# VectorE's order remade in an attention kernel, filler matmuls placed around the routing, and the matmuls of a second layer joined

## What was changed

- Layer 2: the high and low parts of W2 lie side by side, and one matmul of 512 columns multiplies the high activation by both; the low activation stays a matmul of 256 columns. The two 256-column halves of the PSUM bank are added by VectorE in two fused steps with the gate, and ScalarE writes gate times bias into the output tile beforehand.
- Matmuls whose result nobody reads are put at five places between the last chunk's outputs and the threshold search (10, 4, 10, 2 after each half's transposes, and 12), and those after the token lists are raised from 9 to 17, with 10 more after the first transposes of the gathered rows.
- VectorE's order: the statistics of a later chunk move from ahead of the queries to behind the third (or sixth) of 24 maxima reductions; the masked copies of the keys' low part move from the end of a batch's first chunk into the next chunk's reductions; at the start the values come before the last reductions.
- The constant rows of the stacked keys are written by ScalarE, in two parts, and no longer by GpSimd. In the last chunk the early scores come one or two slots later, and the next to last chunk's rescaling moves from GpSimd to VectorE.

The diff, cut to its core:

```diff
         routing.close()
-        w2s = [sb(f"w2s{i}", [P, MT * D], f32r) for i in range(2)]
+        w2s = sb("w2s", [P, 2, MT * D], f32r)
         xt = [sb(f"xt{i}", [P, KD, CAP], f32r) for i in range(2)]
...
                                ACT.Copy, scale=LIFT).then_inc(spread_ready, 1)
+            def constant_keys(first, end):
+                act.activation(ks[96:128, first:end, :].rearrange("p a c -> p (a c)"),
+                               sq[96:128, 0:6, :].rearrange("p a c -> p (a c)")[:, first * 3 * P:end * 3 * P],
+                               ACT.Copy).then_inc(ks_const, 1)
             act.wait_ge(first_in, 16 * FIRST_LOADS)
...
             norm_turned(FIRST_TURNED)
             queries()
+            act.wait_ge(ks_const_in, 16)
+            constant_keys(0, 2)
             act.wait_ge(qlo_ready, KD)
...
             tally.next(misc_full[1])
             project_values(OB)
+            constant_keys(2, NPAIR)
+            maxima(m_stacked[0:1])
             act.wait_ge(late_in, 16 * LATE_LOADS)
             act.activation(cb[:, :], osb[:, 0, :, :].rearrange("p q c -> p (q c)")[:, 0:B_ALL],
                            ACT.Copy)
-            maxima(m_stacked[0:1])
             for t in range(TPC):
...
                             project_values()
                     if has["spread"]:
-                        if slot == 1:
+                        if slot == 2:
                             tally.wait(q_stacked, 16 * 12 * NCH)
                             exponents(0, EARLY)
-                        if slot == 4:
+                        if slot == 6:
                             take_spread(0)
                             take_spread(2)
-                        if slot == 6:
+                        if slot == 8:
                             take_spread(4)
...
                     tally.next(w2_in, 16)
                 n = MT * D // PIECES
-                act.activation(w2s[0][:, i * n:(i + 1) * n], w2raw[:, i * n:(i + 1) * n],
+                act.activation(w2s[:, 0, i * n:(i + 1) * n], w2raw[:, i * n:(i + 1) * n],
                                ACT.Copy).then_inc(w2hi_ready, 1)
+            def gate_b2(n):
+                if n == 0:
+                    tally.next(list_kept)
+                    tally.next(b2_in, 16)
+                act.activation(y[:, n, :], b2c[:, :], ACT.Copy, scale=gate_now[:, n:n + 1])\
+                   .then_inc(b2_gated, 1)
...
                     if 3 <= k < 3 + PIECES:
                         split_w2(k - 3)
+                    if k >= 2 * MT - ST // 2:
+                        for n in (0, 1):
+                            gate_b2(2 * (k - (2 * MT - ST // 2)) + n)
                 if has_next:
...
             maxima()
             scores_for_maxima(OPENING, OPENING + len(MAXB), MAXB, FIRST_GROUPS)
-            pe.wait_ge(ks_const, 1)
+            pe.wait_ge(ks_const, 2)
...
                         maxima()
                     if has["spread"]:
-                        if slot == 3:
+                        if slot == 5:
                             turn_scores(0, 3)
-                        if slot == 5:
+                        if slot == 7:
                             turn_scores(3, 5)
             every_chunk(tally, chunk)
+            def keep_awake(n, to):
+                for i in range(n):
+                    pe.matmul(to[:, :], cb[:, B_ONES:B_ONES + P], cb[:, 0:CT], start=True, stop=True)
...
             last_outputs(3)
+            keep_awake(10, ROUTED[1])
             tally.next(x2n_ready)
...
                                         x2n[:, t, d * P:(d + 1) * P], ident)
                 last.then_inc(last_turned, 1)
+            keep_awake(4, ROUTED[1])
             tally.add(x2T_ready, KD)
             so_far(x2T_ready)
             direct_logits(ROUTED[0], range(TPC)).then_inc(routed, 1)
+            keep_awake(10, ROUTED[1])
...
                                             x2n[:, t, d * P:(d + 1) * P], ident)
                     last.then_inc(last_turned, 1)
+                keep_awake(2, ROUTED[1])
             for h in range(2):
...
                 last = direct_logits(ROUTED[1], range(TPC)[half(h)])
             last.then_inc(routed, 1)
+            keep_awake(12, ROUTE_TURNED[0])
...
                     if n % TPC == 0:
                         tally.next(hid_ready, MT)
-                    tally.wait(y_taken, tally.add(y_taken) - 2)
+                    tally.wait(y_ready, tally.add(y_ready) - 2)
                     for m in range(MT):
-                        for i, (a, b) in enumerate(SPLITS):
-                            last = pe.matmul(YB[n % 2][:, 0:D], hid[a][:, m, n * P:(n + 1) * P],
-                                             w2s[b][:, m * D:(m + 1) * D],
-                                             start=(m == 0 and i == 0), stop=(m == MT - 1 and i == 2))
+                        at_end = m == MT - 1
+                        for wide in (False, True) if at_end else (True, False):
+                            if wide:
+                                last = pe.matmul(YB[n % 2][:, :].rearrange("p (a d) -> p a d", a=2),
+                                                 hid[0][:, m, n * P:(n + 1) * P],
+                                                 w2s[:, :, m * D:(m + 1) * D],
+                                                 start=(m == 0), stop=at_end)
+                            else:
+                                pe.matmul(YB[n % 2][:, 0:D], hid[1][:, m, n * P:(n + 1) * P],
+                                          w2s[:, 0, m * D:(m + 1) * D], start=False, stop=False)
                     last.then_inc(y_full, 1)
...
             for t in range(NT):
                 list_tokens(t)
-            keep_awake(6)
+            keep_awake(6, HIDB[0])
             ranks(1, NE, 2)
-            keep_awake(9)
+            keep_awake(17, HIDB[0])
             for g in range(2):
                 turn_x(g, FIRST_TURNB[g])
+            keep_awake(10, HIDB[0])
             every_expert(tally, expert)
...
                                              cf[:, C_HEAD + j:C_HEAD + j + 1], None, ALU.mult)
                 last.then_inc(kbd_ready, 1)
-                so_far(*ks_in)
-                for part, src in enumerate((khi, klo)):
-                    for s in range(2):
-                        own = cf[:, C_HALF + s:C_HALF + s + 1]
-                        dve.tensor_scalar(kst[part][:, :, s * P:(s + 1) * P],
-                                          src[:, :, 0:P].bitcast(f32), own, None, ALU.mult)
-                        for at in (0, 32):
-                            a = 2 * P + 64 * s + at
-                            last = dve.tensor_scalar(kst[part][:, :, a:a + REM],
-                                                     src[:, :, P:L2].bitcast(f32), own, None,
-                                                     ALU.mult)
-                last.then_inc(kst_ready, 1)
-                for s in ks_in:
-                    tally.add(s, 16 * 6)
+            def masked_keys(part, s):
+                if part == 0 and s == 0:
+                    so_far(*ks_in)
+                    for landed in ks_in:
+                        tally.add(landed, 16 * 6)
+                src, own = (khi, klo)[part], cf[:, C_HALF + s:C_HALF + s + 1]
+                dve.tensor_scalar(kst[part][:, :, s * P:(s + 1) * P],
+                                  src[:, :, 0:P].bitcast(f32), own, None, ALU.mult)
+                for at in (0, 32):
+                    a = 2 * P + 64 * s + at
+                    last = dve.tensor_scalar(kst[part][:, :, a:a + REM],
+                                             src[:, :, P:L2].bitcast(f32), own, None, ALU.mult)
+                if part == 1 and s == 1:
+                    last.then_inc(kst_ready, 1)
...
                 tally.add(q_stacked, 16 * 12)
-            def reduced(first, end, place_values=False, banks=MAXB, groups=GROUPS):
+            def reduced(first, end, place_values=False, banks=MAXB, groups=GROUPS, behind={}):
                 for k in range(first, end):
...
                     if place_values and k == 3:
                         values()
+                    if k in behind:
+                        behind[k]()
...
             dve.wait_ge(kst_clear, 1)
             stage_keys()
+            for part in range(2):
+                for s in range(2):
+                    masked_keys(part, s)
             queries()
...
             negated(slice(0, H // 2))
             first_statistics(1)
-            reduced(OPENING, len(FIRST_GROUPS), groups=FIRST_GROUPS)
-            negated(slice(H // 2, H))
+            reduced(OPENING, OPENING + len(MAXB), groups=FIRST_GROUPS)
             dve.wait_ge(late_in, 16 * LATE_LOADS)
...
             dve.wait_ge(vrem_const, 1)
             values()
+            reduced(OPENING + len(MAXB), len(FIRST_GROUPS), groups=FIRST_GROUPS)
+            negated(slice(H // 2, H))
             def chunk(b, g, parity, has):
-                if has["load"]:
```

(64 more changed lines are left out.)

## What the kernel has to compute

```python
# x (4, 1024, 256), context (4, 154, 256), all float32; 16 heads of 16
q, k, v = norm(x) @ Wq.T + bq, ctx @ Wk.T + bk, ctx @ Wv.T + bv
s = softmax(q . k / 4)                        # per head, over the 154 keys
x = x + (s @ v) / sqrt(sum(s * s))            # a rescaled attention output
# N = 4096 tokens, 8 experts, each takes its k = 1024 best tokens
xt = norm(x); scores = softmax(xt @ Wr); G, idx = top_k(scores.T, 1024)
h = gelu(xt[idx] @ W1 + b1)                   # 256 -> 1024
contrib = G * (h @ W2 + b2)                   # 1024 -> 256
x = x + scatter_add(contrib, idx)
```

## Baseline

| what | value |
|---|---|
| median of 3 runs (lowest to highest) | 776.2 us (775.37 to 778.92) |
| the profiled execution's own time | 780.16 us |
| its span in the trace | 778.3 us |
| TensorE (PE) busy | 704.9 us, 91% |
| VectorE (DVE) busy | 596.2 us, 77% |
| ScalarE (ACT) busy | 367.4 us, 47% |
| GpSimd (POOL) busy | 405.9 us, 52% |

### Profiler output for the unedited kernel

How to read it: one execution, slowest core, us unless ns; L and a number is a source line. 1 busy time by engine, 2 the same in 40 slices (tenths; PEclk the granted TensorE clock), 3 DMA queues, 4 the chain that set the end, 5 groups by cost and what they waited for, 6 DMA issues and landing times.

```text
span 778.3 us, 13789 instructions
## 1 busy us (share of the span) xinstructions
PE 704.9 (91%) x4488; PEld 511.2 (66%) x4489; DVE 596.2 (77%) x1299; ACT 367.4 (47%) x713; POOL 405.9 (52%) x435
## 2 busy tenths in 40 slices
PE   6799999899989989620799999999999999999996
PEld 3544445445444533510479889798897988979896
DVE  6687877878877876678796886968869688796662
ACT  2347677576757667353062351523515234152430
POOL 3254586667656576222607537285472854727215
PEclk9699999999999999655599999999999999999999
DMA  8553573548243560300305434254342543425203
GB/s 220 136 148 88 121 200 96 144 108 216 81 123 85 152 216 21 120 3 0 109 1 130 94 96 59 70 130 93 96 60 67 134 88 101 58 67 134 35 11 45
DMA packets 58697, 76.94 MB, mean 99 GB/s; under 512 B 7168, under 2 KB 46080, under 8 KB 58624
## 3 DMA queue, kind: packets, MB, share of 16 engines
q1 hardware_dynamic: 45888, 58.85, 27.4%
q0 software_dynamic: 12288, 16.79, 13.0%
q10 hardware_dynamic: 480, 0.79, 0.5%
HBM read 38.12 MB, written 16.78 MB: 71 GB/s over the span
## 4 chain that ended last, share of the span: by engine, by line
PE 77%; DVE 13%; POOL 4%; issue 3%; DMA 1%; ACT 1%; DVEq 0%; POOLq 0%; ACTq 0%
PE bank L1315 24%; PE bank L1331 23%; PE bank L1001 5%; PE bank L1020 5%; PE bank L1034 3%; PE bank L1038 3%; PE bank L1043 3%; DVE copies L1675 2%; PE bank L1294 2%; PE bank L985 2%; PE bank L972 2%; PE bank L1058 2%; DVE kst L1404 1%; DVE maxes L1436 1%; DVE bn L1367 1%
## 5 line engine op out<-in xcount | busy, mean ns | idle before, releaser
L1331 PE MATMUL bank<-w2s,hid 128*128 128x256 f32 x1536 | 192.2, 285 | 0.0
L1315 PE MATMUL bank<-xt,w1s 128*128 128x512 f32 x768 | 189.6, 402 | 1.5 <-DVE xt L1813 1.5
L1903 POOL TENSOR_TENSOR sq<-ex 128x512 f32<-128x512 f32 x128 | 140.3, 1112 | 92.2 <-ACT ex L731 91.7
L1331 PEld LDWEIGHTS bank<-w2s,hid 128*128 128x128 f32 x1536 | 187.0, 192 | 0.7
L1315 PEld LDWEIGHTS bank<-xt,w1s 128*128 128x128 f32 x768 | 143.5, 191 | 32.9 <-issue 1.9
L917 ACT ACTIVATE hact<-bank,b1c 128x512 f32<-128x512 f32 x128 | 88.2, 689 | 104.6 <-PE bank L1315 104.6
L1436 DVE TENSOR_REDUCE maxes<-bank 128x3 f32<-128x462 f32 (+1 forms) x192 | 102.4, 580 | 32.2 <-PE bank L1001 31.5
L1992 POOL TENSOR_TENSOR carrier<-carrier 128x1 f32<-128x1 f32 x72 | 31.9, 443 | 159.9 <-DVE tok_next L1790 106.0
L2012 POOL DMA_INDIRECT out_dram<-y,tok_now x64 | 105.4, 1647 | 14.4 <-issue 9.6
L1825 DVE TENSOR_TENSOR hid<-hact,hid 128x512 fp32r<-128x512 f32 x128 | 109.4, 855 | 2.2
L907 ACT ACTIVATE xt<-bank 128x512 fp32r<-128x512 f32 x32 | 19.1, 599 | 144.1 <-PE bank L1294 144.1
(11 more groups left out here) (194 smaller groups left out, 902.4 us busy)
## 6 DMA issues: line engine op xcount, KB each, us to landing
w1raw<-w_dram SPq DMA_DIRECT2D x8, 1024.0 KB, 8.1
w2raw<-w_dram SPq DMA_DIRECT2D x8, 1024.0 KB, 5.5
qs<-qhi SPq DMA_DIRECT2D x60, 128.0 KB, 3.5
ks<-kst SPq DMA_DIRECT2D x96, 48.0 KB, 2.0
xc<-x_dram SPq DMA_DIRECT2D x8, 512.0 KB, 4.0
xr<-x_dram SPq DMA_DIRECT2D x8, 512.0 KB, 5.3
out_dram<-x SPq DMA_DIRECT2D x8, 512.0 KB, 5.5
x2n_rows<-x2n SPq DMA_DIRECT2D x8, 512.0 KB, 3.4
```

Source lines behind the costliest of these rows:

```text
L1315: last = pe.matmul(HIDB[k % 4][:, :], w1s[a][:, at:at + P], xt[b][:, d, h * CT:(h + 1) * CT], start=(i == 0 and d == 0), stop=(i == 2 and ...
L1331: last = pe.matmul(YB[n % 2][:, 0:D], hid[a][:, m, n * P:(n + 1) * P], w2s[b][:, m * D:(m + 1) * D], start=(m == 0 and i == 0), stop=(m == ...
L1903: pool.tensor_tensor(sq[:, (quad % 2) * 4 + 2 * i + part, :], e, e, ALU.mult)\
```

## On the chip

Faster: a run takes 1.5% less time than it did.

The changed kernel takes 767.32 us (median of 4 runs, 766.16 to 767.57), the kernel before beside it 776.88 us (4 runs, 775.37 to 778.92). The ratio on record is 0.9846 with a 95% interval of 0.982 to 0.9871: 1.5% faster. These two medians by themselves give 0.9877, or 1.2%, and how the ratio on record was formed cannot be read from these eight runs. On a later occasion the changed kernel took 768.10 us beside 780.43 us of the kernel before, a quotient of 0.9842. So the gain lies between 9.6 and 12.3 us.

The account below looks back on a forecast made before the run. TensorE was taken to bound the experts and nearly the attention, with routing a chain of short steps at the lower clock. Terms 2.5 + 3 + 3.5 + 1 + 1.5, about 11.5 us, gave 766.0 us, 8 in 10 between 758.0 and 773.0.

Parts of the forecast that it names:

- Layer 2: Experts' layer 2: one wide matmul for two narrow ones saves some 5 ns, about 2.5 us over 512 places.
- The filler matmuls: Routing and first expert: fillers in idle gaps hold the upper clock, saving some 3 us and another 3.5 us.
- VectorE's order in the chunks: Attention chunks: two stalls, 5 us, should go; new stalls among the maxima return more than half; net 1 us.
- The start: Kernel start: statistics and values leave the path, 1.5 us.
- The term at the expert: First expert: 12 matmuls at 235 instead of 455 ns, with second transposes and gathered rows' turn, give 3.5 us.
- That fillers may delay real work: Filler places: some fillers may delay real work by a fraction, a caveat to the sum of about 11.5 us.

## Afterwards

### Why the prediction was right

The forecast was 766.0 us, and 767.32 was measured. The main cause of the gain is TensorE's own time in two places that lie wholly on the path: without the filler matmuls the kernel takes 771.42 us, and with layer 2 unjoined 771.62. The start gives nearly as much, 771.13 us when it is put back. Of the terms added up in the forecast, those for layer 2 and for the fillers had the right mechanism, one too small and one too large; the start was too small and had the wrong mechanism; and VectorE's order had the wrong sign. That 766.0 came so near is in part luck, since these errors cancel. As a gain, 10.2 us were forecast from the 776.2 us of before, and 9.6 to 12.3 us were measured.

- Layer 2, forecast 2.5 us: right in its mechanism, too small. The step read 235 ns for a matmul of 512 columns from layer 1 and 120 ns for one of 256, and so saved 5 ns wherever one takes the place of two (unrounded, 235.6 and 119.9 ns, it is 4). The period of an expert fell from 48.31 to 47.85 us, which is 7 ns for each of its 64 places; with the 512 columns split in two again, and all else as changed, it is 48.31 us. That makes 3.7 us.
- The filler matmuls, forecast 3 us in the routing and 3.5 us at the first expert: right in its mechanism. With them the granted clock from 310 to 330 us is 1.00, without them 0.55, and the last logits take 1.87 instead of 3.46 us. Taking them out costs 3.3 to 4.1 us by the medians and 4.7 us by the traces: 2.9 in the routing, its 12 transposes included, as forecast, and 1.8 from there to the first expert. The term at the expert was nearly twice what it gave, since it was sized from a trace in which the clock rose only after 12 matmuls (5.46 us); without fillers in the changed kernel it rose within them (4.47 us). In these two traces without new fillers the clock rose at different moments, and the forecast took one of them for the rule.
- VectorE's order in the chunks, forecast a net gain of 1 us: this step failed. It held that new stalls would return somewhat more than half of the 5 us that two old waits cost. They returned all or more: with the old order put back the kernel took 765.23 us against 767.32 and 768.10 (the ranges overlap), and on the old start the order made no difference (770.88 against 771.13 us). The wait of 2.57 us in each of two chunks went, but three chunks that had no such wait became 1.2 to 2.0 us longer, 4.5 us together: statistics of 1.7 us fall among reductions with three banks of slack, and in the dearest of the three masked keys of 2.5 us as well. The waits were worth less than they were long: with the clock held, chunks with them took 35.38 and 35.01 us, and 34.06 and 33.65 without them, 2.7 us for the two; only where the clock fell behind the wait were they worth 5.8 us (kernel before) to 7.1 us (old order alone put back). The forecast counted the two waits at full length and the price by a guess, where the price was to be counted over every chunk that gets the insertions.
- The start, forecast 1.5 us because statistics and values leave the path: this step failed in its mechanism, and its size was too small for want of the cause. The first score waits for the first negated maxima, and in both kernels these statistics and values come behind them (the statistics at 27.85 us before and 22.73 after); the change leaves the statistics there and puts the values earlier, not later. Putting the whole start back costs 3.0 to 3.8 us. What counted was a cast of the key constants on GpSimd, 2.75 us long, under which a pair of VectorE's steps took 2.92 us instead of 0.40. In the trace of before it showed as a busy VectorE (a pair of masked-key steps from 14.38 us on, where the three other pairs took 0.40 us), and was read as work. Behind it the first values' projection waited for VectorE, TensorE idled for 3.7 us, and the projection then ran at the lower clock, 3.75 us instead of 1.89. The first negated maxima came 2.7 us later with the constants alone put back, and 5.1 us later with the whole start; the first score came 2.4 and 4.6 us later, and with the projection's wait alone only 0.2 us.
- That fillers may delay real work, for which the forecast took back 1.3 us: not seen. They lie in idle time; behind the last ones of the routing TensorE still waits 0.64 us for GpSimd.
- The last two chunks lost 1.5 us in the traces, which the forecast did not have. The longer wait of TensorE there (3.17 us instead of 1.98, for the exponentials) fits the shifted slots of the early scores; this was not tried alone.

The Trainium skill, in "SBUF — State Buffer", section "Who interferes with whom", says that VectorE and GpSimd have a port pair in common that one instruction holds for its whole length, so that the other blocks fully, and that VectorE's tensor_scalar can be in the mode that needs it; whether these steps were in that mode no trace shows. The traces agree with the block: the blocked pair of steps is about as long as the cast (2.92 us under 2.75 us before, 2.92 under 3.08 with the constants alone put back), and in the kernel before VectorE's next step starts at 17.21 us, 0.11 us behind the cast's end.

The Trainium skill, in "TensorE: Matmul & The Clock Gate", section "Back-to-back issue gap", gives a gap of N / 2.4 + 2.5 ns at the upper clock for matmuls by themselves. As an estimate by that page, two matmuls of 256 columns in place of one of 512 would cost 2.5 ns. The runs show 7 ns (48.31 against 47.85 us for 64 places), in which a weight load per place is saved, too; the measurement decides.

### What to carry to other kernels

Size an insertion into a pipelined loop by every trip that receives it, not only by the trip whose wait it removes: here two waits of 2.6 us went and three other chunks paid 1.2 to 2.0 us each. Price a wait by what its chunk or trip becomes without it, and look at the granted clock behind it: here the same wait was worth 1.3 us with the clock held and up to 4.1 us where it fell. Look for one instruction that takes many times as long as its like, even where the engine counts as busy: it may be held by another engine; here moving that one's work gained more than the reordering. Idle stretches of TensorE ahead of real matmuls can be filled with unread ones where the granted clock of the stretch is at the lower level, and it pays by those real matmuls behind them that lie on the path. The routing's first 16 logits also became shorter, 1.97 instead of 3.62 us, and that gained nothing, since the transposes behind them waited for VectorE either way.

### What the runs showed of the hardware that was not expected

- VectorE's two steps of 52 elements on 128 partitions took 2.91 to 2.92 us under a GpSimd cast of 3072 elements on 32 partitions (2.75 to 3.08 us) in four profiled executions, and 0.40 to 0.41 us at the start of the kernels without it. The held time shows as the instruction's own duration, not as idle time. The same steps took up to 2.10 us in the chunks, as under GpSimd's squares in the kernel before (2.05 us).
- The projection's wait at the start costs 0.2 us alone, and 2.4 us more until the first negated maxima when the cast lies ahead of it: the idle time was 3.66 instead of 0.88 us, the granted clock behind it 0.50 instead of 1.00, and the same 8 matmuls took 3.75 instead of 1.96 us. In a fourth trace, with 3.55 us of idle time, the clock was still 1.00 at first and the 8 matmuls took 2.96 us.
- The old order's second chunks took 35.01 to 38.18 us in three profiled kernels, the new order's 33.65 to 34.07 in all. In chunk 3 the same wait was followed by a granted clock of 0.57 (148 to 152 us) and 0.50 (144 to 148 us) in two of the three, and of 1.00 (148 to 152 us) in the third. What the old order gains on average it loses in steadiness.
